# Second attention loop: the turned one-hot of the destination rows made by ScalarE in two passes in place of one VectorE instruction

### What does this kernel compute?

```python
h = (x @ W).reshape(n, heads, ch)
es = (h * a_src).sum(-1)
ed = (h * a_dst).sum(-1)
e = jax.nn.leaky_relu(es[src] + ed[dst], SLOPE)
m = jax.ops.segment_max(e, dst, num_segments=n)
w = jnp.exp(e - m[dst])
den = jax.ops.segment_sum(w, dst, num_segments=n)
alpha = w / den[dst]
msg = h[src] * alpha[:, :, None]
out = jax.ops.segment_sum(msg, dst, num_segments=n)
```

### Which lines change?

Where `C` is 1, VectorE no longer compares `dlow` with the partition's number. ScalarE computes `daway = |p - dlow|` and then `dhot = relu(1 - daway)`, which is 1 where the two are equal and 0 elsewhere. The first pass stands at step 0 of the body, ahead of that step's row scaling; the second at step 2, one step ahead of the copy of the source scores. Both write bf16 tiles of 128 x 2048. The loop with four heads keeps the VectorE instruction.

```diff
--- before.py
+++ after.py
@@ -859,6 +859,8 @@
         if C == 1:
             elow, ehot = sb(ctx, "elow", [P, U * P], BF16), sb(ctx, "ehot", [P, 2, U * P], BF16)
             away = sb(ctx, "rel_distance", [P, U * P], BF16)
+            daway = sb(ctx, "dst_distance", [P, U * P], BF16)
+            s_daway = sem("dst_distance")
             rtab, rrest = sb(ctx, "rel_table", [P, 2, 3], BF16), sb(ctx, "rel_rest", [P, 2])
             part2 = sb(ctx, "iota_part2", [P, 2])
             pr = k.psum(ctx, "rel_vals", [P, 512])
@@ -944,6 +946,21 @@
 
                 for r in range(RB):
                     hand((0, r))
+                act.wait_ge(s_zero, 1)
+
+                def dst_away(m):
+                    j = number(m)
+                    act.wait_ge(s_dlow[m[1] % 2], 16 * ((j // 2 if isinstance(j, int) else m[0] * 2 + m[1] // 2) + 1))
+                    after(act, s_dhot, j)
+                    settled(act, k.passed)
+                    nc.scalar.activation(daway[:, :], dlow[m[1] % 2][:, :], ACT.Abs, scale=-1.0, bias=part2[:, 0:1]).then_inc(s_daway, 1)
+
+                def dst_hot(m):
+                    j = number(m)
+                    act.wait_ge(s_daway, j + 1)
+                    after(act, s_vals, j)
+                    settled(act, k.passed)
+                    nc.scalar.activation(dhot[:, :], daway[:, :], ACT.Relu, scale=-1.0, bias=1.0).then_inc(s_dhot, 1)
 
                 def rel_away(b, x):
                     j = number(b)
@@ -984,6 +1001,11 @@
                     for u in range(U):
                         if u == 0 and exists(b) and exists(far):
                             hand(far)
+                        if C == 1 and exists(m):
+                            if u == 0:
+                                dst_away(m)
+                            if u == 2:
+                                dst_hot(m)
                         if u == 1 and exists(m):
                             chain_cuts(m)
                         if u == 3 and exists(m):
@@ -1060,7 +1082,7 @@
                     j = number(m)
                     h = m[1] % 2
                     way = slice(None, None, -1)
-                    if u == 1:
+                    if u == 1 and C > 1:
                         dve.wait_ge(s_dlow[h], 16 * (j // 2 + 1) if isinstance(j, int) else 16 * (m[0] * 2 + m[1] // 2 + 1))
                         after(dve, s_vals, j)
                         v.tensor_scalar(dhot[:, :], dlow[h][:, :], k.iota_part[:, 0:1], None, ALU.is_equal).then_inc(s_dhot, 1)
```

### What does the profiler show before the change?

One profiled execution on the slowest core, in us unless ns is written; L12 is line 12 of the kernel. 1 busy time (PEld: TensorE's weight loads), 2 busy tenths in 40 slices (PEclk: granted clock), 3 DMA queues, 4 the chain that ended last, 5 costly groups with the idle time before them and its releaser, 6 DMA issues. The chain is left out here.

```text
span 3894.8 us, 79602 instructions
## 1 busy us (share of the span) xinstructions
PE 2807.7 (72%) x12098; PEld 1697.1 (44%) x12099; DVE 2794.8 (72%) x9329; ACT 2486.0 (64%) x7509; POOL 2452.2 (63%) x2521
## 2 busy tenths in 40 slices
PE   4656777777777458877778877357888888888874
PEld 1434444444444335545455545243333333333364
DVE  3477777777777846777767766576888888888845
ACT  0267778877878446677767776326666666666622
POOL 0177777777775057777777777306777777777700
PEclk9777677777778766676876786757999999999987
DMA  0644444444443245555555555335455554555421
GB/s 22 201 129 134 129 134 133 134 133 129 134 134 87 67 136 155 158 158 155 149 157 158 158 147 158 109 107 158 141 145 144 143 145 138 145 145 143 133 72 66
DMA packets 242983, 518.43 MB, mean 133 GB/s; under 512 B 66247, under 2 KB 135061, under 8 KB 242789
## 3 DMA queue, kind: packets, MB, share of 16 engines
q0 software_dynamic: 119808, 329.87, 31.2%
q1 hardware_dynamic: 115925, 180.20, 14.2%
q10 hardware_dynamic: 7056, 6.53, 0.5%
HBM read 476.02 MB, written 40.37 MB: 133 GB/s over the span
## 5 line engine op out<-in xcount | busy, mean ns | idle before, releaser
L934 POOL DMA_INDIRECT ring<-h_rows,idx x1664 | 1618.5, 973 | 797.5 <-issue 386.9
L1235 PE MATMUL sum<-ring,hot 128*128 128x264 f32 (+1 forms) x3328 | 1421.2, 556 | 31.0 <-issue 5.5
L1008 ACT ACTIVATE ring<-ring 128x64 f32<-128x64 f32 (+1 forms) x4160 | 1182.8, 364 | 0.1
L1714 POOL DMA_INDIRECT rows<-x_rows,idx x832 | 796.6, 958 | 363.6 <-issue 185.0
L1057 DVE TENSOR_TENSOR acc<-acc,sum 128x264 f32 (+1 forms) x1664 | 703.5, 423 | 435.0 <-PE sum L1235 409.3
L1905 PE MATMUL sum<-rows,hot 128*128 128x458 f32 x1664 | 801.7, 584 | 175.5 <-DVE hot L1818 148.9
L1235 PEld LDWEIGHTS sum<-ring,hot 128*128 128x128 f32 x3328 | 764.7, 262 | 216.4 <-issue 51.7
L1035 DVE TENSOR_SCALAR hot<-iota_row,dst_step 128x128 f32<-128x128 f32 x1664 | 503.7, 303 | 124.5 <-PE sum L1235 74.7
L1827 DVE TENSOR_TENSOR acc<-acc,sum 128x458 f32 x832 | 522.4, 628 | 35.3 <-DVE acc L1827 22.0
L1905 PEld LDWEIGHTS sum<-rows,hot 128*128 128x128 f32 x1664 | 261.9, 189 | 482.4 <-DVE hot L1818 356.0
L1732 ACT ACTIVATE distance<-iota_row,et_step 128x200 f32<-128x200 f32 x832 | 374.3, 450 | 28.1 <-issue 20.5
(11 more groups left out here) (285 smaller groups left out, 3080.6 us busy)
## 6 DMA issues: line engine op xcount, KB each, us to landing
dlow<-dst_local_by_step SPq DMA_DIRECT2D x156, 512.0 KB
ring<-h_rows,idx POOLq DMA_INDIRECT x1664
elow<-relation_by_step SPq DMA_DIRECT2D x52, 512.0 KB
rows<-x_rows,idx POOLq DMA_INDIRECT x832, 2.8
x_turned<-xt SPq DMA_DIRECT2D x52, 128.0 KB, 2.8
x_turned_block<-x_turned SPq DMA_DIRECT2D x52, 128.0 KB
x_and_loop_rows<-x_and_loop SPq DMA_DIRECT2D x52, 128.0 KB
h_rows<-hout ACTq DMA_DIRECT2D x49, 130.0 KB
```

The lines of the kernel that those rows point to most:

```text
L934: pool.indirect_dma_start(out=ring[:, r * U + u, 0:D + C], out_offset=None, in_=rows_d, in_offset=bass.IndirectOffsetOnAxis(ap=idx[:, r * ...
L1008: last = nc.scalar.activation(ring[:, slot, o], ring[:, slot, o], ACT.Copy, scale=ring[:, slot, D + c:D + c + 1])
L1235: nc.tensor.matmul(ps[u % 4][:, 0:W], hot[:, u, :], ring[:, r * U + u, :], start=True, stop=True).then_inc(s_mm, 1)
L1714: pool.indirect_dma_start(out=rows[:, u, 0:D + 1], out_offset=None, in_=k.x1_d, in_offset=bass.IndirectOffsetOnAxis(ap=idx[:, u:u + 1], ax ...
```

### How long did it take before?

| quantity | value |
|---|---|
| median of 3 runs | 3891.39 us (3887.09 to 3893.7) |
| time of the profiled execution | 3896.61 us |
| its span | 3894.8 us |
| mean granted TensorE clock | 0.802 of full speed |
| busy: TensorE / VectorE / ScalarE / GpSimd | 2807.7 / 2794.8 / 2486.0 / 2452.2 us |
| gathers of both attention loops (L934) | 1664, 1618.5 us busy |
| edge-type passes on ScalarE (L953, L960) | 104 and 104, 206.5 and 196.9 us busy |
| `dhot` of the second loop | 52 of the 104 executions of L1066 |

### Faster or slower?

Change in run time: -0.18%.

| | median us | range, runs | second loop: gathers' mean length |
|---|---|---|---|
| before | 3890.18 | 3880.45 to 3895.26, 20 | 0.974 us |
| changed | 3881.95 | 3876.06 to 3889.65, 20 | 0.955 us |

The ratio changed / before is 0.9982, 95% interval 0.9975 to 0.9989: 8 us less, just inside 0.2%. The profiled execution of the changed kernel has a span of 3881.0 us. In the changed kernel the gather is L936, the two passes are L956 and L963, the relation passes (ScalarE's one-hots of the edge types) L970 and L977, the copy behind the wait for rows L990 and the exponentials L996.

The account below looks back on a forecast made before the run. The prediction took GpSimd's back-to-back row gathers to bound the second attention loop; 13 us saved on stretched gathers, less 3 us returned at the loop's end, made 10 us net and 3881 us, range 3870 to 3898.

Parts of the forecast that it names:

- GpSimd sets the pace: Second attention loop: row gathers follow each other with only the 0.30 us issue gap, 20.45 us per batch of 16.
- the compare costs 52 x 0.25 = 13 us by stretching gathers: Second loop: gathers beside VectorE's compare last about 0.25 us longer in the mean; removing it saves 13 us over 52 batches.
- VectorE's own time is slack there: Second loop: the removed VectorE instruction of 0.75 us stood in slack, so its own time is worth nothing.
- ScalarE's 3.8 us per batch fill its wait of 4.6 us for rows and leave 0.8 us: Second loop: two added ScalarE passes, about 3.8 us per batch, mostly fill idle time before the gathered rows, leaving 0.8 us.
- the ring: Second loop: a ring of four batches absorbs the 0.8 us lateness of batches that wait only 3.0 us.
- the end of the loop gives 3 us back: Last batches of the second loop: no slack for the passes, one wait being 0.48 us, so 3 us are added.
- the strongest way to the other side: Second loop: ScalarE becomes the pace at about 20.9 us per batch; in all batches, 23 us lost, giving 3915 us.
- The likeliest class: Whole kernel: faster by over 0.2%, chance 0.57.

### Why was the prediction right?

The main cause, stated outright: the VectorE compare of 128 x 2048 bf16 stretched GpSimd's row gather beside it, and the gathers set the pace of the second attention loop. In the kernel before, the gathers of that loop last 20.1 us beyond 0.95 us each, 12.9 us of it in gathers that overlap a compare; in the changed kernel it is 7.2 us in all. With one such compare put back into the changed kernel beside ScalarE's two passes, its result unused, the time rose by 12.7 us (3881.95 to 3894.67) and the gathers' mean went from 955 back to 973 ns; with the compare taken out of the kernel before and nothing in its place, which leaves the destination scores out of the result, it fell by 12.7 us (3890.75 to 3878.01). ScalarE's passes stretch nothing (gathers that overlap them last 0.95 us) and stand in time in which ScalarE waited, so most of this is kept: the change gained 8.2 us, and 9.1 in a second set of runs.

Step by step:

- That GpSimd sets the pace, right. It has only its 0.30 us issue gap before each gather in both kernels; the period of a batch went with the gathers' length, from 20.457 to 20.145 us, and the time from the loop's first gather to its last from 1061.6 to 1046.5 us.
- That the compare costs 52 x 0.25 = 13 us by stretching gathers, right: 12.9 us in the trace, 12.7 us by the clock, twice. The spread of single stretches given for it, 0.07 to 0.43 us, is 0 to 0.48 us over all 52, by when the compare starts. The trace of the kernel with the compare put back is less tidy: 9.8 us lie in gathers that overlap the compare, and others have 3.8 us more than in the changed kernel, mostly beside the last scan of the score chain (8.5 us against 4.4).
- That VectorE's own time is slack there, right for this change: in the kernel before, ScalarE waited for gathered rows in every batch, 4.46 us in the mean, so that an earlier score chain would have waited for rows all the same. It isn't so without bound. With three reduces of the same place, 2.3 us per batch, which stretched no gather, the changed kernel still took 15.4 us more (3896.47 against 3881.07), at 20.456 us per batch and with ScalarE late in 47 batches of 50.
- That ScalarE's 3.8 us per batch fill its wait of 4.6 us for rows and leave 0.8 us, right: the wait fell to 0.92 us. (The 4.6 us leave out two long first waits, 22.39 and 10.70 us; without the first alone it is 4.7.) ScalarE came late in 13 batches of 50, and the ring took it up: GpSimd never waited longer for it than 0.3 us.
- That the end of the loop gives 3 us back, the size about right, the reason wrong and the place not shown. The kernel with neither compare nor passes was 3.9 us faster than the changed one, and the kernel with both compare and passes 3.9 us slower than the one before, an interval of -0.4 to 6.6 us. The term rested on a single wait of 0.48 us in the last batch but one, which the passes would overrun. In the changed kernel the same batch still waits 1.95 us for its rows, and the last one 2.19 us, so ScalarE is not late there. From the start of the last gather to that of the last add it took 35.0 us against 33.0 before, but 34.5 us in the kernel with neither. So the term came out by luck, and these traces don't place the cost.
- That ScalarE would become the pace at 20.9 us per batch, the strongest way to the other side: single batches came to it (the longest took 20.91 us), the mean did not.

The sum, 13 less 3, gave 3881 us; measured were 3881.95 and, in a second set, 3881.07 us. As a difference the kernel gained 8.2 and 9.1 us where 10 were forecast. The likeliest class, faster by over 0.2%, was missed in the first set (ratio 0.9982) and met in the second (0.9973). The closeness of the absolute time owes something to the three runs of before having a median 1.2 us higher than the twenty.

The Trainium skill, page "SBUF — State Buffer", section "Who interferes with whom", says that VectorE and GpSimd share one pair of SBUF ports, that a VectorE instruction in a 2-port mode, which a `tensor_scalar` can enter, contends for it, and that whichever of the two issues first holds the pair for its whole instruction while the other blocks. It also says that ScalarE has SBUF ports of its own and that `tensor_reduce` never contends. The trace agrees in the main: 1.30 us for a gather beside the compare, 0.95 us beside ScalarE's passes, 0.95 us beside the reduces; in the kernel before, a compare that starts 0.57 us or more into a gather leaves it at 0.95 us and takes up to 0.89 us itself. That the compare runs in a 2-port mode no trace here shows. On who holds the ports the measurement goes another way in part: a compare that started 0.10 to 0.46 us after a gather still lengthened it, to as much as 1.32 us. The same section says that `tensor_tensor` with both inputs in SBUF contends with GpSimd instructions that read SBUF, but that a probe did not see it stall DMA. Here the gather reads its indices from SBUF, and beside such adds it lasted 1.15 us in the mean: the first half agrees, and on the second the measurement decides for an indirect gather.

### What carries over to other kernels?

Where GpSimd issues gathers back to back and waits only for itself, read the length of single gathers, not only their number: one that is longer than its neighbours has something beside it, and whatever that is costs the whole kernel its stretch. Then ask which engine has a wait that ends last anyway; five times more work there (3.8 us for 0.75) can still be the better bargain, as long as its wait is longer than the work. Count both limits before moving more: here ScalarE had 0.92 us of wait per batch left after the change, and 2.3 us of VectorE work that stretched no gather used it up and lengthened the batch by 0.3 us.

### What did the runs show of the hardware?

- Whether a gather is stretched hangs on which starts first. In the kernel before, a gather that starts 0.14 us or more after a 0.75 us compare lasts what is left of the compare and about 0.82 us (1.02 to 1.43 us in 31 cases). One that started 0.10 to 0.46 us ahead of it ends 0.12 us after it (0.97 to 1.32 us in 16 cases). One that started 0.57 us or more ahead keeps its 0.95 us, and then the compare can be the longer one, up to 0.89 us.
- A VectorE add of two float32 operands in SBUF (128 x 576, 0.76 us) stretches an indirect gather much as the bf16 compare does: gathers beside it last 1.15 us in the mean, single ones up to 1.53 us. A maximum-reduce of the same 576 columns (0.75 us) leaves them at 0.95 us. I had expected the add to be harmless.
- The loop's own adds (128 x 258, one operand in PSUM, 16 per batch) and its float32 compares of 128 columns overlap 683 and 600 of the 832 gathers, and all stretching that is left in the changed kernel is 7.2 us, 4.4 us of it in gathers that overlap the last scan of the score chain (0.47 us). Nearly all of these started while that scan was already running.
